# Local attention layers: token shift by DMA inside SBUF, gates behind the output product, normed inputs later in ScalarE's turn

### What is the reference?

```python
def shift_tokens(t):
    a, s = jnp.split(t, 2, -1)
    s = jnp.pad(s, ((0, 0), (1, 0), (0, 0)))[:, :-1]
    return jnp.concatenate([a, s], -1)
...
def ffn_layer(x, g, bln, W1, b1, W2, b2):
    mu = x.mean(-1, keepdims=True)
    var = ((x - mu) ** 2).mean(-1, keepdims=True)
    xn = (x - mu) / jnp.sqrt(var + 1e-05) * g + bln
    hg = xn @ W1 + b1
    a, gate = jnp.split(hg, 2, -1)
    return a * jax.nn.gelu(gate, approximate=False) @ W2 + b2
...
for i in range(DEPTH):   # DEPTH = 6
    # attn_layer: q, k l2-normed, rotated, windows of 32 that see the one before,
    # softmax, values, Wo; 16 heads of 64
    x = attn_layer(shift_tokens(x), Wqkv[i], q_scale[i], k_scale[i], Wo[i]) + x
    x = ffn_layer(shift_tokens(x), ln_g[i], ln_b[i], W1[i], b1[i], W2[i], b2[i]) + x
```

### What does the change do?

- `shift` and `shift2` leave ScalarE and become two DMAs each, issued by SyncE, with semaphores that count 16 per DMA.
- TensorE transposes the normed inputs behind j = 3 of the q and k work in place of j = 1, and takes the three gate products behind the attention's output product in place of ahead of it.
- ScalarE makes the normed inputs behind Exp (j = 1), takes their transposes after j = 3, and does the Gelus behind the first guess and the square, with the table loaded by an instruction of its own.
- The negation of the mean moves from GpSimd (on the scaled mean) to VectorE (on the mean).

```diff
@@ bank_uses
-            if j == 1 and ffn_at("gate", T) is not None:
+            if j == 3 and ffn_at("gate", T) is not None:
                 use(g, "xn", ffn_at("gate", T))
         if 0 <= T < NTILE:
             use(g, "x", T)
-        if ffn_at("gate", T) is not None:
-            for k in range(3):
-                use(g, "gate", ffn_at("gate", T), k)
         if next_values(T):
...
         for it, half, part in out_chunks(T):
             if part == 0:
                 use(o, "attn", it, half)
+        if ffn_at("gate", T) is not None:
+            for k in range(3):
+                use(g, "gate", ffn_at("gate", T), k)
@@ sync
+            def shift(T):
...
+                if it >= B and t == 0:
+                    sp.wait_ge(f_free, fi["out", it - B] + 1)
+                if it >= 2:
+                    sp.wait_ge(g_full, gi["x", T - 2 * NT] + 1)
...
+                sp.dma_start(xs[0:64, it % 2, c0:c0 + 128], x[0:64, base:base + 128]).then_inc(xs_moved[T % NT], 16)
+                sp.dma_start(xs[64:128, it % 2, c0 + skip:c0 + 128], x[64:128, base - 1 + skip:base + 127]).then_inc(xs_moved[T % NT], 16)
+            def shift2(it):
+                sp.wait_ge(o_free, oi["attn", it, 1] + 1)
...
+                sp.dma_start(xs2[0:64, :], x[0:64, base:base + S]).then_inc(xs2_moved, 16)
+                sp.dma_start(xs2[64:128, 1:S], x[64:128, base:base + S - 1]).then_inc(xs2_moved, 16)
...
             for T in range(NTILE):
+                if is_tile(T + AHEAD + 1):
+                    shift(T + AHEAD + 1)
...
                 earlier_inputs(T)
+                if T % NT == 2 and T >= NT + 2:
+                    shift2(T // NT - 1)
@@ gpsimd rstd_of
-                nc.gpsimd.tensor_tensor(nmr[:], mv[:, :, 0], rstd[:], ALU.mult).then_inc(shift_done, 1)
-                pool.wait_ge(shift_done, it + 1)
-                nc.gpsimd.tensor_scalar(nmr[:], nmr[:], -1.0, None, ALU.mult).then_inc(nmr_done, 1)
+                pool.wait_ge(neg_done, it + 1)
+                nc.gpsimd.tensor_tensor(nmr[:], mv[:, :, 0], rstd[:], ALU.mult).then_inc(nmr_done, 1)
@@ tensor slot
-                    if j == 1 and gates is not None:
+                    if j == 3 and gates is not None:
                         ffn_norm(gates)
...
-                if gates is not None:
-                    for k in range(3):
-                        ffn_gate(gates, k)
...
                     for chunk in out_chunks(T):
                         attention_out(*chunk)
+                if gates is not None:
+                    for k in range(3):
+                        ffn_gate(gates, k)
@@ scalar slot
-                if gates is not None:
-                    norm(gates)
...
                         if gates is not None:
-                            take_xnT(gates)
+                            norm(gates)
+                    if j == 3 and gates is not None:
+                        take_xnT(gates)
...
-                if gates is not None:
-                    for k in range(3):
-                        gate(gates, k)
-                    act.preload_act_table_set(LN_EXP)
...
                 if is_tile(T + AHEAD):
                     squares(T + AHEAD)
-                if is_tile(T + AHEAD + 1):
-                    shift(T + AHEAD + 1)
+                if gates is not None:
+                    act.preload_act_table(ACT.Gelu)
+                    for k in range(3):
+                        gate(gates, k)
+                    act.preload_act_table_set(LN_EXP)
...
-                it, t = tile_at(T)
-                if t == 2 and 0 <= it - 1 < NIT - 1:
-                    shift2(it - 1)
@@ vector norm_stats
+                nc.vector.tensor_scalar(mv[:, :, 0], mv[:, :, 0], -1.0, None, ALU.mult).then_inc(neg_done, 1)
```

More of the change, by code:

```diff
@@ L149, in dense_attention @@
         s_x1 = sem("a_x1_kept")
+        s_xF = sem("a_x_transposed")
         s_stats, s_aggr, s_mv = sem("a_stats_done"), sem("a_aggr_begun"), sem("a_mv_done")
@@ L160, in dense_attention @@
         dense.pv_full, dense.pv_total = pv_full, G * B
-        dense.d_free = d_free
+        dense.d_free, dense.s_xF = d_free, s_xF
         def turns(engine, body, counters):
@@ L270, in body @@
                         stack(b + 1, 0)
+                    if isinstance(b, int) and b == B and g < 3:
+                        local.shift(g)
             turns(sp, body, [])
@@ L516, in body @@
                                 nc.scalar.activation(P[:, ge % 2, i, t, :], full()[:], ACT.Exp, scale=SCORE_SCALE).then_inc(a_free, 1)
[L517 to L521, removed]
+                        if isinstance(b, int) and b == B and (g, j) == (2, 0):
+                            local.squares(0)
                         if j == values_at[-1] and values:
@@ L531, in body @@
                             if not cur:
-                                local.shift(2)
                                 local.first_guess(0)
@@ L540, in body @@
                     nc.scalar.copy(keep.xF[:, bass.ds((b - 1) * S, S)], full()[:]).then_inc(a_free, 1)
+                    act.wait_ge(a_free, ua.now() + 2)
+                    act.sem_inc(s_xF, 1)
             turns(act, body, [ua])
@@ L838, in local_layers @@
         f_full, f_free = sem("ps_f_full"), sem("ps_f_free")
-        xs_done, xs2_done = sem("xs_done"), sem("xs2_done")
+        xs_moved, xs2_moved = [sem(f"xs_moved{k}") for k in range(NT)], sem("xs2_moved")
         sq_done, ss_done, sm_done, rn_done = sem("sq_done"), sem("ss_done"), sem("sm_done"), sem("rn_done")
@@ L846, in local_layers @@
         seeded, xw_moved = sem("scores_seeded"), [sem(f"earlier_inputs_moved{k}") for k in range(2)]
-        shift_done, nmr_done, hid_done = sem("mean_scaled"), sem("nmr_done"), sem("gates_done")
+        neg_done, nmr_done = sem("mean_negated"), sem("nmr_done")
         m0_taken = sem("first_values_taken")
@@ L911, in load_first @@
                     load(0, n)
-            sync_part = Kept()
-            sync_part.load_first = load_first
-            dense.sync(sp, sync_part)
+            def shift(T):
+                it, t = tile_at(T)
+                base = (it % B) * S + 128 * t
+                c0 = W + 128 * t
+                skip = 1 if t == 0 else 0
+                if T == 0:
+                    sp.wait_ge(s_init, 1)
+                if it < B and t == 0:
+                    sp.wait_ge(dense.s_xF, it + 1)
+                if it >= B and t == 0:
+                    sp.wait_ge(f_free, fi["out", it - B] + 1)
+                if it >= 2:
+                    sp.wait_ge(g_full, gi["x", T - 2 * NT] + 1)
+                elif it == 1:
+                    sp.wait_ge(g_full, gi["qk", T - NT, 0] + 1)
+                sp.dma_start(xs[0:64, it % 2, c0:c0 + 128], x[0:64, base:base + 128]).then_inc(xs_moved[T % NT], 16)
+                sp.dma_start(xs[64:128, it % 2, c0 + skip:c0 + 128], x[64:128, base - 1 + skip:base + 127]).then_inc(xs_moved[T % NT], 16)
+            def shift2(it):
+                sp.wait_ge(o_free, oi["attn", it, 1] + 1)
+                if it == 0:
+                    sp.wait_ge(s_init, 4)
+                else:
+                    sp.wait_ge(f_full, fi["ln", it - 1] + 1)
+                base = (it % B) * S
+                sp.dma_start(xs2[0:64, :], x[0:64, base:base + S]).then_inc(xs2_moved, 16)
+                sp.dma_start(xs2[64:128, 1:S], x[64:128, base:base + S - 1]).then_inc(xs2_moved, 16)
             def earlier_inputs(T):
@@ L926, in earlier_inputs @@
                     sp.dma_start(xw[0:W, 0, 0, :], xw[0:W, 0, 1, :]).then_inc(xw_moved[T % 2], 16)
+            sync_part = Kept()
+            sync_part.load_first, sync_part.shift = load_first, shift
+            dense.sync(sp, sync_part)
             load_early(1)
+            shift(3)
+            shift(4)
             for T in range(NTILE):
+                if is_tile(T + AHEAD + 1):
+                    shift(T + AHEAD + 1)
                 layer = (T + AHEAD) // (NT * B) + 1
@@ L945, in sync @@
                         load(layer, n)
+            shift2(NIT - 1)
             for b in range(B):
@@ L1096, in project_qk @@
                 if j == 0:
-                    pe.wait_ge(xs_done, 2 * (T + 1))
+                    pe.wait_ge(xs_moved[T % NT], 32 * (T // NT + 1))
                 nc.tensor.matmul(bank_g("qk", T, j)[:], xs[:, it % 2, W + 128 * t:W + 128 * t + 128], wqk[:, S * j:S * j + S],
@@ L1163, in ffn_in @@
                 ps = keep.ps_2[:, 1, :] if final else bank_f("ln", it)
-                pe.wait_ge(xs2_done, 2 * (it + 1))
+                pe.wait_ge(xs2_moved, 32 * (it + 1))
                 for t in range(NT):
@@ L1261, in full_g @@
                 return ps_g[n % NG]
-            def shift(T):
-                it, t = tile_at(T)
[L1266 to L1280, removed]
             def take_value_weights(layer, part):
@@ L1356, in slot @@
                 gates = ffn_at("gate", T)
-                if T == NTILE + 2:
-                    shift2(NIT - 1)
```

(7 more changed lines are left out.)

### What does the profiler show before the change?

The page is one execution under the profiler, slowest core; times in us unless marked ns, Lnnn a source line. Parts: engine busy times, 40 slices in busy tenths (PEclk is TensorE's granted clock), DMA queues, the critical chain, the costliest instruction groups (busy, mean ns, idle before and its releaser), DMA issues.

```text
span 1894.3 us, 48747 instructions
## 1 busy us (share of the span) xinstructions
PE 1747.2 (92%) x19866; PEld 1002.8 (53%) x19866; DVE 1713.4 (90%) x1751; ACT 1408.2 (74%) x2603; POOL 1245.2 (66%) x916
## 2 busy tenths in 40 slices
PE   7999997688999999999999999999999999999886
PEld 2233322355656566556555655565556555655553
DVE  6787976899999999999999999999999999999954
ACT  0465665588888788878887888788878887888742
POOL 3011114799787778887778777778777788777731
PEclk8699998799999999999999999999999999999999
DMA  5111110000100000100001000010000010000000
GB/s 162 59 52 53 58 41 19 4 7 6 34 12 31 6 18 8 37 31 6 14 9 37 22 18 6 18 33 11 31 6 18 8 37 6 6 15 9 6 6 23
DMA packets 42501, 46.53 MB, mean 25 GB/s; under 512 B 7552, under 2 KB 34432, under 8 KB 42288
## 3 DMA queue, kind: packets, MB, share of 16 engines
q1 hardware_dynamic: 42288, 43.50, 7.7%
HBM read 32.80 MB, written 4.39 MB: 20 GB/s over the span
## 4 chain that ended last, share of the span: by engine, by line
PE 42%; DVE 33%; POOL 10%; issue 7%; ACT 7%; DMA 1%; SPq 0%; DVEq 0%; POOLq 0%; ACTq 0%
DVE rot L1475 6%; PE ps_g L1098 6%; DVE ss L1453 5%; PE ps_g L1142 5%; PE ps_o L1154 5%; PE ps_g L1184 4%; DVE rcos L1461 4%; PE ps_s L1129 4%; POOL rstd L1012 3%; PE ps_f L1194 3%; PE ps_s L364 3%; DVE PT L1447 3%; PE ps_o L381 3%; DVE ss_max L1431 3%; PE ps_g L359 3%
## 5 line engine op out<-in xcount | busy, mean ns | idle before, releaser
L983 POOL TENSOR_TENSOR rsin<-qk,scaled_tab 128x1024 f32<-128x1024 f32 x192 | 456.3, 2400 | 25.9 <-issue 25.9
L1098 PE MATMUL ps_g<-wqk,xs 128*128 128x512 f32 x768 | 415.5, 624 | 31.5 <-ACT qk L1291 11.2
L1154 PE MATMUL ps_o<-zT,M 128*128 128x256 f32 x1536 | 348.2, 380 | 0.0
L1154 PEld LDWEIGHTS ps_o<-zT,M 128*128 128x128 f32 x1536 | 289.4, 190 | 70.4 <-issue 29.0
L1336 ACT COPY zT<-ps_g 128x512 f32<-128x512 f32 x384 | 197.2, 600 | 166.5 <-PE ps_g L1142 165.9
L1107 PEld LDWEIGHTS ps_g<-ident,rot 128*128 128x128 f32 x1536 | 195.7, 144 | 212.2 <-issue 159.1
L1007 POOL TENSOR_TENSOR Pl<-Pl,rden_l 128x1024 f32<-128x1024 f32 x96 | 184.6, 1923 | 114.7 <-DVE rcos L1468 102.0
L1291 ACT COPY qk<-ps_g 128x512 f32<-128x512 f32 x376 | 223.9, 596 | 44.4 <-PE ps_g L1098 37.0
L1107 PE MATMUL ps_g<-ident,rot 128*128 128x128 f32 x1536 | 235.6, 278 | 2.8 <-ACT xnT L1349 2.3
L1461 DVE TENSOR_TENSOR rcos<-qk,scaled_tab 128x2048 f32<-128x2048 f32 x96 | 225.8, 2352 | 9.9
L1475 DVE TENSOR_TENSOR rot<-rcos,rn 128x2048 f32<-128x2048 f32 x96 | 234.2, 2440 | 0.4 <-issue 0.3
(11 more groups left out here) (145 smaller groups left out, 2863.9 us busy)
## 6 DMA issues: line engine op xcount, KB each, us to landing
wqk<-in_wqk SPq DMA_DIRECT2D x24, 256.0 KB, 3.0
Q<-q_parts SPq DMA_DIRECT2D x48, 96.0 KB
K<-k_parts SPq DMA_DIRECT2D x48, 96.0 KB
xw<-xw SPq DMA_DIRECT2D x96, 48.0 KB, 1.8
wvT<-in_wvT SPq DMA_DIRECT2D x6, 512.0 KB, 4.3
wo<-in_wo SPq DMA_DIRECT2D x6, 512.0 KB, 4.9
scaled_tab<-in_tab SPq DMA_DIRECT2D x24, 128.0 KB, 2.1
w<-in_w SPq DMA_DIRECT2D x6, 341.0 KB, 3.2
```

Source lines behind the costliest of these rows:

```text
L983: nc.gpsimd.tensor_tensor(r4[:, :, :, e, :], n4[:, :, :, 1 - e, :], sin[:, :, :, e, :].broadcast_to([128, 2, H, DH // 2]), ALU.mult).then_ ...
L1098: nc.tensor.matmul(bank_g("qk", T, j)[:], xs[:, it % 2, W + 128 * t:W + 128 * t + 128], wqk[:, S * j:S * j + S], start=True, stop=True).th ...
L1154: last = nc.tensor.matmul(ps_o[:, 0:256], M[(it // B) % 2][:, h, :], zT[:, h, 256 * half:256 * half + 256], start=h == 0, stop=h == H - 1)
```

### How long did it take before?

| | |
|---|---|
| median of 3 runs | 1896.44 us (1893.04 to 1897.27) |
| the profiled execution's own time | 1896.29 us |
| its span | 1894.3 us |
| PE, DVE, ACT, POOL busy | 92%, 90%, 74%, 66% |
| chain that ended last | PE 42%, DVE 33%, POOL 10%, issue 7%, ACT 7% |
| ScalarE Ln and Exp of the first guess (L1296, L1300), mean | 261 and 229 ns |
| ScalarE shift copies into xs (L1273, L1274), mean | 281 and 295 ns |
| ScalarE shift copies into xs2 (L1279, L1280), mean | 618 and 616 ns |
| DMA within SBUF into xw, issue to landing | 1.8 us |

### Did it help?

The kernel now needs 3.6% more time.

The changed kernel takes 1964.07 us, median of 4 runs (1960.68 to 1970.47), against 1896.07 us for the kernel before: ratio 1.0365, 95% interval 1.0334 to 1.0397. It is 68 us slower. The profiled execution's span is 1958.9 us.

What follows compares the result with a forecast made beforehand. The prediction took VectorE and one tight hand-over per batch item, the wait for scores, to bound the kernel; 2.0 us more in each of 22 gate slots gave +44 us, so 1940 us, range 1900 to 1968.

Steps and rivals of the forecast that it cites:

- The change acts in the gate slot, and the other slots keep their length: Slots with the gates: ScalarE is full there and the critical chain lengthens, 37 to 64 us over 22; other slots stay VectorE's.
- The product is held by the last Gelu and starts 1.7 to 2.9 us later: Gate slot, TensorE: weighted-input product needs the third gate's PSUM bank, so starts at 1234.3 to 1235.5, not 1232.63.
- the wait of the logarithm for GpSimd's operand (`sm`): Gate slot, ScalarE: Ln may wait, its operand landing only at 1230.23 while ScalarE would be there at about 1228.9.
- The GpSimd step taken off the norm falls on slack: Norm, GpSimd: one step fewer, where GpSimd has slack in most slots; no gain was entered for it.
- The four normed-input operations add 1.51 us ahead of the Gelus: Gate slot, ScalarE: these operations now stand behind Exp and ahead of the Gelus, 1.51 us of the 3.9 us added.
- The wait for scores grows by as much as the product is late: Gate slot, VectorE: its 1.0 us wait per item for scores grows by the product's delay, 1.7 to 2.9 us.
- the sum, 2.0 us a slot and 44 us: Gate slots: the loss taken as 2.0 us in each of 22 full gate slots, +44 us, within 37 to 64 us.
- The other way named, VectorE's wait vanishes and the time is 1874 us: Gate slot: ScalarE reaches the gates in time, the 1.0 us wait per item disappears, 22 us in all; faster given 0.15.

### Why the loss was forecast, and why it came out half as large again

The main cause: the change put ScalarE's table load and three Gelus behind the logarithm, exponential and square of a later tile. TensorE, in order, holds the weighted-input product and the next scores until the last Gelu frees its PSUM bank. That product started 13.0 us after VectorE's subtraction in place of 10.2 us, VectorE waited for the scores 110.5 us in all in place of 31.7 us, and the kernel went from 1896 to 1964 us. With that one move made alone, the kernel before took 1986.5 us. The second cause is that ScalarE makes the normed inputs later: with the Gelus put back alone the changed kernel took 1931.4 us, with both put back 1877.0 us.

The prediction, step by step:

- The change acts in the gate slot, and the other slots keep their length: right. The gate slot went from 16.22 to 19.29 us, the others moved by 0.1 us or less. The 3.07 us times 22 slots are 67.5 of the 68 us.
- The product is held by the last Gelu and starts 1.7 to 2.9 us later: it was 2.80 us by the means of 19 slots each. The direction and the carrier were right; the value taken for the sum, 2.0 us, was too low. The prediction had named what made the difference, the wait of the logarithm for GpSimd's operand (`sm`), as something that "may" happen; it stood in the range and not in the value taken. It happened in all 19 slots: the operand landed 7.17 us after the subtraction and the logarithm began at 7.20. From the landing at 1230.23 us in the kernel before, the first guess (0.49 us), the square (1.90) and table load with Gelus (3.13) end at 1235.8 us, 3.1 us after the old start of the product; the operand then landed 0.53 us sooner (7.17 against 7.70 us), which leaves 2.6. The rest is the clock: in six of the 19 slots TensorE ran through two stretches at half clock, the gate products came late too, and the product started 13.1 to 13.6 us after the subtraction in place of 12.8.
- The GpSimd step taken off the norm falls on slack, so that the sum puts it at nothing: not so in the gate slot. GpSimd began `rsin`, which stands ahead of `sm`, 0.55 us after the subtraction in place of 1.17, `rot` took 2.33 us in place of 2.86, and `sm` landed 0.53 us sooner. By the chain above this makes the loss about 0.5 us a slot smaller. Two kernels with the negation on GpSimd and TensorE's old order (the one before with the Gelus late, and with the shift by DMA) had the old times, 2.85 and 7.69 us; all that had the negation on VectorE and TensorE's new order had the new ones. Which of the two parts it was is not shown.
- The four normed-input operations add 1.51 us ahead of the Gelus: wrong in that form. With them put back at the start of the slot the product started no sooner (12.80 us against 13.01), since the logarithm waits for GpSimd either way. What they cost is elsewhere: they delay ScalarE's copy of a projection, and with it the bank that TensorE needs for the transposes. With the Gelus back in place, moving the normed inputs back as well took the kernel from 1931.4 to 1877.0 us, 54 us (on two chips, on which the kernel before took 1896.4 and 1894.1 us).
- The wait for scores grows by as much as the product is late, with product and scores of fixed length: this step failed. TensorE's longer waits let its granted clock fall from 2.4 to 1.2 GHz more often. From product to maxima it was 3.85 us in place of 3.51 on average, 5.39 us in the three of 19 slots in which the low clock lay there, and 5.60 us with the normed inputs put back first in ScalarE's slot and the Gelus left late, where it lay there in every slot. Further matmuls on TensorE in that wait, whose result nobody reads, brought it to 3.45 us, though they were too long and the kernel became slower (2023.1 against 1994.8 us).
- So the sum, 2.0 us a slot and 44 us, missed 0.8 us of later product and 0.34 us of slower scores; 3.14 us times 22 are 69 us.
- The other way named, VectorE's wait vanishes and the time is 1874 us: this did not happen with the change as made, but the time is near what the rest of it gives. With ScalarE's two moves undone, and TensorE's order, the DMA shift and the negation on VectorE kept, the kernel took 1877.0 us, 0.94% below the one before. The way there was another: VectorE's wait shrank only by 7 us over the span (31.7 to 24.4), and `rot` by 11 us (234.2 to 223.6).

The Trainium skill, in "TensorE: Matmul & The Clock Gate", Part 1, says that the array runs at 1.2 GHz when it has been idle and at 2.4 GHz once it is busy. The traces agree: with the normed inputs put back first and the Gelus late, a granted clock of 1.00, then 0.54 behind 5.4 us of which TensorE worked 1.2.

The two moves are not additive. With the Gelus early, the normed inputs in the later place cost 54 us; with the Gelus late, the later place was 31 us cheaper than the early one. In the latter case TensorE has a long wait somewhere in any case, and the later place splits it: part falls ahead of the output product, and less stands right ahead of the critical product. In 15 of 19 slots of the changed kernel the low clock lay on the output and gate products; in nine of them the critical product started no later for it (12.8 to 12.9 us), in the other six up to 0.8 us later.

What stays open: the DMA shift alone was 0.44% slower, with longer waits ahead of the transposes and the low clock in 9 of 19 gate slots in place of 5; that this is the cause was not isolated. Nor was it separated which part of the change shortens `rot` and so brings most of the 0.94% once ScalarE's moves are undone: TensorE's order, the GpSimd step that is gone, or both.

### What carries over to other kernels?

Before moving work later in one engine's order, name the buffer that it frees and the first instruction elsewhere that waits for that buffer in order; cost the move from that wait, not from busy shares. Sum a chain by its releasers: an operation that waits for another engine anyway absorbs what stands ahead of it, and work taken out there gives nothing back. Where TensorE is made to wait, cost what follows the wait at both clocks, and look whether critical work stands there.

### What did the runs show of the hardware?

- A wait of 4.3 us on TensorE in a well-filled kernel made the next 3.5 us of work take 5.7 us (product 2.00 to 3.80, scores 1.49 to 1.94). It came in every one of 19 slots of that kernel (normed inputs first, Gelus late). With the Gelus alone moved late in the kernel before, waits of 2.3 to 3.7 us ahead of the product did it in 14 of 19 slots. In the changed kernel, where 1.3 to 4.0 us of waiting stood earlier, ahead of the output product, it came in 3 of the 4 slots in which 2.9 us of wait were left right ahead of the product, and in none of the 15 in which 0.9 to 1.5 us were left.
- A GpSimd operation on 32 elements a partition (`sm`) took 2.25 us in the gate slots, where VectorE's multiplication of two SBUF tiles (`rot`, 2.33 us) had begun 0.27 us before it, and 0.32 us in most others (for one at 1211.03 us of the kernel before, `rot` came 2 us later). So `sm` ends 1.9 us later than it would at 0.32 us; ScalarE's logarithm waited 0.92 us of it in the changed kernel's slot from 1257 us on. The Trainium skill, in "SBUF — State Buffer", section "Who interferes with whom", says that a VectorE instruction with two SBUF inputs contends with a GpSimd instruction that reads SBUF, through a shared port pair that it calls an exclusive lock. The trace agrees: `sm` ended at 1265.54 us, behind `rot` at 1265.35 us. And `rot` took 2.86 us in the gate slots of the kernel before, where GpSimd's `rsin` ended 0.71 us after `rot` had begun, and 2.33 us in those of the changed kernel, where it ended 0.18 us after.
- Within SBUF, the 168 DMAs of 32 KB into `xs` landed 1.9 us after their issue (median), and no engine's waits name them.
